# Two-layer perceiver: the expert layer computed on tokens sorted by expert, through HBM, instead of densely

## What was changed

The work is cut into 32 jobs, one layer of one group each: first layer 0 of all groups, then layer 1. The jobs fall into four parts of 8 groups (two halves in each layer). A job ends with the router: the top two experts and the gap of their logits. When the 8 jobs of a part have done that, one sort on PE and VectorE gives each of the 2 x 1024 token rows a place in a list ordered by expert, with every expert's stretch rounded up to 128 rows, at most 23 tiles. GpSimd scatters the normalised tokens to HBM with indirect transfers (16 of 128 rows in a part); then for each tile SyncE loads the weights of its expert (128 x 768 or 128 x 1156 f32) and its rows, PE transposes and multiplies, and the result is stored to HBM. After the part's last tile GpSimd gathers each job's two rows per token (16 indirect transfers a part) and VectorE adds them with their shares. Layer 1 of a group begins from that sum. Context and its projections are loaded and computed per job, so each context is loaded twice; the token state of all groups stays in SBUF. The scheduler has a fifth queue, SyncE's, and newly tuned priorities. The diff is cut to the expert part.

```diff
+NJ = 2 * NG
...
+PARTS = ((0, 0, 8), (0, 8, 16), (1, 0, 8), (1, 8, 16))
+NP = len(PARTS)
+PART_OF = {(l, g): p for p, (l, a, b) in enumerate(PARTS) for g in range(a, b)}
+PART_JOBS = [[NUMBER[l, g] for g in range(a, b)] for l, a, b in PARTS]
...
+def tiles_in(p):
+    return 2 * (PARTS[p][2] - PARTS[p][1]) + E_N - 1
+TILE0 = [sum(tiles_in(k) for k in range(p)) for p in range(NP + 1)]
+NT = TILE0[NP]
+GMAX = max(b - a for _, a, b in PARTS)
+NW, NX, NXT, NH, NTH, NY, NR = 5, 4, 3, 3, 2, 4, 2
+BLOB = (768, 1156)
...
+        "sort": ((PE, .7), (DVE, 2.7)), "scat": ((POOL, 1.1),), "gath": ((POOL, 1.1),), "mix": ((DVE, .6),),
...
+    def experts(p):
+        l, jobs = PARTS[p][0], PART_JOBS[p]
+        add("sort", p, 0, *[("route", n, 0, DVE) for n in jobs])
+        for n in jobs:
+                add("scat", n, m, ("sort", p, 0, DVE))
+        for t in range(tiles_in(p)):
+            q = TILE0[p] + t
+            def tile(back):
+                r = max(k for k in range(NP) if TILE0[k] <= q - back) if q >= back else 0
+                return r, q - back - TILE0[r]
+            def old(kind, back, e):
+                return [(kind, *tile(back), e)] if q >= back else []
+            def old_h(back):
+                if q < back:
+                    return []
+                r, m = tile(back)
+                return [("tup", r, m, step_parts("tup", r, m)[-1][0])]
+            add("wload", p, t, ("sort", p, 0, DVE), *old("tdown", NW, DVE))
+            add("xload", p, t, ("scat", jobs[-1], 1, POOL), *old("tT", NX, VACT))
+            add("tT", p, t, ("xload", p, t, SP), act=old("tup", NXT, PE))
+            slot = old("tdown", NH, PE)
+            add("tup", p, t, ("tT", p, t, VACT), ("wload", p, t, SP), act=old_h(NTH) if l == 0 else slot,
+                dve=slot)
+            add("tdown", p, t, ("tup", p, t, step_parts("tup", p, t)[-1][0]), dve=old("ystore", NY, SP))
+            add("ystore", p, t, ("tdown", p, t, DVE))
+        for n in jobs:
+                add("gath", n, m, ("ystore", p, tiles_in(p) - 1, SP), *([("mix", ENDS[END_AT[n] - NR], 0, DVE)] if END_AT[n] >= NR else []))
+            add("mix", n, 0, ("gath", n, 1, POOL), ("route", n, 0, VACT))
+            if l:
+                add("xstore", n, 0, ("mix", n, 0, DVE))
...
+                elif kind == "wload":
+                    q = TILE0[n] + m
+                    k = q % NW
+                    l = PARTS[n][0]
+                    sp.wait_ge(sort_step, SORT_N * n + SORT_N)
+                    wait(sp, y_done, q + 1 - NW)
+                    e = sp.value_load(expert[n][0:1, m:m + 1], min_val=0, max_val=E_N - 1)
+                    sp.dma_start(blob[k][:, 0:BLOB[l]],
+                                 blob_d[l][bass.ds(e, 1), :, :].rearrange("e p f -> (e p) f")).then_inc(blob_in[k], 16)
+                elif kind == "xload":
+                    q = TILE0[n] + m
+                    sp.wait_ge(rows_out[n], 32 * len(PART_JOBS[n]))
+                    wait(sp, xgT_done, q + 1 - NX)
+                    sp.dma_start(xg[:, q % NX, :], rows_d[n % 2][128 * m:128 * m + 128, :]).then_inc(xg_in[q % NX], 16)
+                elif kind == "ystore":
+                    q = TILE0[n] + m
+                    sp.wait_ge(y_done, q + 1)
+                    sp.dma_start(made_d[n % 2][128 * m:128 * m + 128, :], yt[:, q % NY, :]).then_inc(y_out[q % NY], 16)
+                elif kind == "xstore":
+                    sp.wait_ge(mix_step, 3 * END_AT[n] + 3)
+                    sp.dma_start(out_d[JOBS[n][1]], xall[:, JOBS[n][1], :]).then_inc(x_out, 16)
+            sp.wait_ge(x_out, NG * 16)
...
+                elif kind == "scat":
+                    p = PART_OF[l, g]
+                    pool.wait_ge(sort_step, SORT_N * p + 9)
+                    pool.wait_ge(rows_clear, 32)
+                    k = 2 * (g - PARTS[p][1]) + m
+                    pool.indirect_dma_start(out=rows_d[p % 2], out_offset=bass.IndirectOffsetOnAxis(ap=row[p][:, k:k + 1], axis=0),
+                                            in_=xnall[:, g, :], in_offset=None).then_inc(rows_out[p], 16)
+                elif kind == "gath":
+                    p = PART_OF[l, g]
+                    for k in range(NY):
+                        pool.wait_ge(y_out[k], 16 * len(range(k, TILE0[p + 1], NY)))
+                    e = END_AT[n]
+                    wait(pool, mix_step, 3 * (e - NR) + 3)
+                    k = 2 * (g - PARTS[p][1]) + m
+                    pool.indirect_dma_start(out=yb[:, e % NR, m, :], out_offset=None, in_=made_d[p % 2][0:128 * tiles_in(p), :],
+                                            in_offset=bass.IndirectOffsetOnAxis(ap=row[p][:, k:k + 1], axis=0)
+                                            ).then_inc(yb_in[e % NR], 16)
...
-                elif kind == "up":
-                    if m == 0:
-                        pe.wait_ge(xnT_done[s], at(i, l, 3, 3))
-                        if i == 0:
-                            pe.wait_ge(experts1_in if l else experts0_in, 16 * EXPERT_LOADS)
-                    wt = w13 if l == 0 else w1
+                elif kind == "sort":
+                    p, jobs = n, PARTS[n][2] - PARTS[n][1]
+                    pe.wait_ge(jscaled_done, 3 + NP)
+                    pe.wait_ge(route_step, route_at(max(PART_JOBS[p]) + 1))
+                    cols = E_N * jobs
+                    nc.tensor.matmul(ps[:, 0:cols], c("before"), either[p][:, :, :], start=True, stop=False)
+                    nc.tensor.matmul(ps[:, 0:cols], c("ones"), counted[p][:, 0:jobs, :], start=False, stop=True)
+                    nc.tensor.matmul(ps[:, cols:cols + E_N], c("ones"), counted[p][:, jobs, :], start=True,
+                                     stop=True).then_inc(full, 1)
+                elif kind == "tT":
+                    q = TILE0[n] + m
+                    pe.wait_ge(xg_in[q % NX], 16 * (q // NX) + 16)
+                    nc.tensor.transpose(ps[:, 0:128], xg[:, q % NX, :], ident).then_inc(full, 1)
+                elif kind == "tup":
+                    q = TILE0[n] + m
+                    pe.wait_ge(blob_in[q % NW], 16 * (q // NW) + 16)
+                    pe.wait_ge(xgT_done, q + 1)
                     for k in range(4):
-                        ins = nc.tensor.matmul(ps[:, k * 128:k * 128 + 128], wt[:, m, k * 128:k * 128 + 128],
-                                               xnT[s][:, :], start=True, stop=True)
+                        ins = nc.tensor.matmul(ps[:, k * 128:k * 128 + 128], blob[q % NW][:, k * 128:k * 128 + 128],
+                                               xgT[:, q % NXT, :], start=True, stop=True)
                     ins.then_inc(full, 1)
-                elif kind == "down":
-                    wt, nk = (w2a, 2) if l == 0 else (w2b, 4)
-                    semaphore, n, k = read(("up", s, l, m))
-                    pe.wait_ge(semaphore, i * n + k)
+                elif kind == "tdown":
+                    q = TILE0[n] + m
+                    nk = 4 if PARTS[n][0] else 2
+                    wait_h(pe, n, m)
                     for k in range(nk):
-                        ins = nc.tensor.matmul(ps[:, 0:128], HT[s][m % SLOTS][:, k * 128:k * 128 + 128],
-                                               wt[:, m, k, :], start=(k == 0), stop=(k == nk - 1))
+                        ins = nc.tensor.matmul(ps[:, 0:128], hT[:, q % NH, k * 128:k * 128 + 128],
+                                               blob[q % NW][:, 512 + 128 * k:640 + 128 * k], start=(k == 0), stop=(k == nk - 1))
                     ins.then_inc(full, 1)
...
+                elif kind == "tT":
+                    q = TILE0[n] + m
+                    wait_full(act, step)
+                    if q >= NXT:
+                        wait_full(act, ("tup", *tile(q - NXT)))
+                    nc.scalar.copy(xgT[:, q % NXT, :], ps[:, 0:128]).then_inc(xgT_done, 1)
...
+                    nc.vector.max(top8[s][:, :], logits).then_inc(route_step, 1)
+                    dve.wait_ge(route_step, base + 1)
+                    nc.vector.tensor_tensor(gap[:, n:n + 1], top8[s][:, 0:1], top8[s][:, 1:2],
+                                            ALU.subtract).then_inc(route_step, 1)
+                    nc.vector.max_index(at8[s][:, :], top8[s][:, :], logits).then_inc(route_step, 1)
+                    dve.wait_ge(route_step, base + 3)
+                    nc.vector.tensor_tensor(chosen[p][:, h, :, :], at8[s][:, 0:2].unsqueeze(2).broadcast_to((128, 2, E_N)),
+                                            c("iota8").rearrange("p (a e) -> p a e", a=2), ALU.is_equal).then_inc(route_step, 1)
+                    dve.wait_ge(route_step, base + 4)
...
+                elif kind == "tup":
+                    q = TILE0[n] + m
+                    if q >= NH:
+                        wait_full(dve, ("tdown", *tile(q - NH)))
+                    if PARTS[n][0] == 0:
+                        dve.wait_ge(th_done, q + 1)
+                        h = hT[:, q % NH, 0:256]
```

(172 more changed lines are left out.)

1003 lines of the change are left out of this document (482 added, 521 removed).

## The program it belongs to

```python
# layer 0, after a layernorm: hidden 256, gated (the two best of the two best groups of a softmax)
topk_w = topk_w / topk_w.sum(-1, keepdims=True)
# layer 1, after a layernorm: 128 -> 512 -> 128
top_vals, top_idx = jax.lax.top_k(flat_x @ W_router + b_router, 2)
router_weights = softmax(sparse_logits)          # over the chosen two
for e in range(8):
    h = jax.nn.relu(flat_x @ W1[e] + b1[e])
    y = h @ W2[e] + b2[e]
    w = router_weights[:, e] * any(top_idx == e)
    final_output = final_output + y * w[:, None]
```

## The kernel as it stood

| what | before |
|---|---|
| median of 3 runs | 1132.23 us |
| span of the profiled execution | 1131.3 us |
| PE busy | 1068.6 us (94%) |
| VectorE (DVE) busy | 816.9 us (72%) |
| ScalarE (ACT) busy | 768.2 us (68%) |
| GpSimd (POOL) busy | 510.8 us (45%) |
| chain that ended last | PE 61%, DVE 14%, ACT 12%, issue 4%, DMA 4%, POOL 3% |
| DMA moved | 30.19 MB, mean 27 GB/s; 230 and 258 GB/s in the first two fortieths |
| load of one group's context, 514 KB | 3.8 us from issue to landing |
| load of one group's tokens, 64 KB | 1.9 us from issue to landing |

### Profiler output for the unedited kernel

The page is one execution under the profiler, slowest core; times in us unless marked ns, Lnnn a source line. Parts: engine busy times, 40 slices in busy tenths (PEclk is TensorE's granted clock), DMA queues, the critical chain, the costliest instruction groups (busy, mean ns, idle before and its releaser), DMA issues.

```text
span 1131.3 us, 32601 instructions
## 1 busy us (share of the span) xinstructions
PE 1068.6 (94%) x11880; PEld 912.1 (81%) x11880; DVE 816.9 (72%) x2769; ACT 768.2 (68%) x2449; POOL 510.8 (45%) x714
## 2 busy tenths in 40 slices
PE   7596989999999999999999999999999999999898
PEld 5365978888878879788887888889888788888698
DVE  3354886777778876796778678686877767688675
ACT  5584377767586678759567875858757876866842
POOL 5357334246455345453542645344453444443430
PEclk9888999999999999999999999999999999999899
DMA  7720000000020000010000000001000000000000
GB/s 230 258 58 20 1 2 1 7 25 23 4 76 2 2 25 4 24 41 21 4 25 20 24 23 3 5 20 42 23 20 4 2 2 4 2 5 2 2 3 7
DMA packets 17739, 30.19 MB, mean 27 GB/s; under 512 B 2216, under 2 KB 14640, under 8 KB 16944
## 3 DMA queue, kind: packets, MB, share of 16 engines
q1 hardware_dynamic: 15280, 27.06, 7.7%
q10 hardware_dynamic: 2304, 1.05, 0.3%
HBM read 27.05 MB, written 1.05 MB: 25 GB/s over the span
## 4 chain that ended last, share of the span: by engine, by line
PE 61%; DVE 14%; ACT 12%; issue 4%; DMA 4%; POOL 3%; SPq 1%; DVEq 0%; ACTq 0%; POOLq 0%
PE bank L1008 13%; PE bank L1016 13%; PE bank L901 7%; PE bank L894 4%; ACT P L1056 4%; PE bank L914 4%; PE bank L976 3%; PE bank L868 3%; PE bank L861 3%; ACT PT L1067 3%; PE bank L993 2%; DVE P L1343 2%; DMA maskb<-mask_in 1%; ACT P L1059 1%; PE bank L982 1%
## 5 line engine op out<-in xcount | busy, mean ns | idle before, releaser
L1008 PE MATMUL bank<-xnT,w 128*128 128x128 f32 x2048 | 259.5, 278 | 0.9 <-DVE P L1346 0.6
L1008 PEld LDWEIGHTS bank<-xnT,w 128*128 128x128 f32 x2048 | 242.4, 193 | 7.1 <-issue 3.6
L1067 ACT COPY PT<-bank 128x512 f32<-128x512 f32 x256 | 151.1, 595 | 37.7 <-PE bank L901 36.2
L901 PE MATMUL bank<-cst,P 128*128 128x128 f32 x1024 | 156.9, 282 | 3.4 <-ACT P L1059 1.5
L1056 ACT ACTIVATE P<-P,nmax 128x257 f32<-128x257 f32 x256 | 131.9, 517 | 29.9 <-DVE nmax L1215 29.3
L901 PEld LDWEIGHTS bank<-cst,P 128*128 128x128 f32 x1024 | 116.3, 144 | 31.0 <-issue 16.7
L1059 ACT ACTIVATE P<-bank,nmax 128x257 f32<-128x257 f32 x256 | 124.4, 500 | 21.9 <-DVE nmax L1219 21.4
L1016 PE MATMUL bank<-w2b,P 128*128 128x128 f32 x1024 | 131.5, 276 | 1.6 <-DVE P L1353 1.6
L1215 DVE CUSTOM_DVE_ANT_0 P<-bank,maskb,mscale 128x257 f32<-128x257 f32 x256 | 113.6, 480 | 24.1 <-PE bank L894 22.7
L1016 PEld LDWEIGHTS bank<-w2b,P 128*128 128x128 f32 x1024 | 122.2, 192 | 3.9 <-issue 2.3
L1363 DVE SCALAR_TENSOR_TENSOR xs<-bank,comb,xs 128x128 f32<-128x128 f32 x256 | 87.4, 342 | 45.4 <-PE bank L1016 40.9
(11 more groups left out here) (134 smaller groups left out, 2248.8 us busy)
## 6 DMA issues: line engine op xcount, KB each, us to landing
ctxT<-ctx_in SPq DMA_DIRECT2D x16, 514.0 KB, 3.8
maskb<-mask_in SPq DMA_DIRECT2D x64, 128.5 KB, 2.8
w<-w_in SPq DMA_DIRECT2D x2, 2048.0 KB, 8.4
w2b<-w2b_in SPq DMA_DIRECT2D x1, 2048.0 KB, 13.9
wsq<-wsq_in SPq DMA_DIRECT2D x1, 1032.0 KB
xin<-x_in SPq DMA_DIRECT2D x16, 64.0 KB, 1.9
w2a<-w2a_in SPq DMA_DIRECT2D x1, 1024.0 KB, 11.1
out<-xs ACTq DMA_DIRECT2D x16, 64.0 KB, 1.6
```

Of the source, the lines that this page charges most:

```text
L901: ins = nc.tensor.transpose(ps[:, k * 128:k * 128 + 128], P[s][:, 2 * m + k // 2, (k % 2) * 128:(k % 2) * 128 + 128], ident)
L1008: ins = nc.tensor.matmul(ps[:, k * 128:k * 128 + 128], wt[:, m, k * 128:k * 128 + 128], xnT[s][:, :], start=True, stop=True)
L1067: nc.scalar.copy(PT[:, place, m % 2 * 512:m % 2 * 512 + 512], ps[:, :]).then_inc(pt_done[s], 1)
```

## Timing with the edit

The edit saved 9.6% of the run time.

The changed kernel takes 1024.84 us in the median of four runs (1021.21 to 1029.13), against 1132.55 us for the kernel before beside it: ratio 0.9044, 95% interval 0.9003 to 0.9084. It is 108 us faster, a little over half of the 202 us that were forecast, and lies above the forecast range.

What follows compares the result with a forecast made beforehand. The prediction took PE to set the time of the kernel before. For the changed kernel it summed 200 us start, 640 us middle and 100 us last part to 940 us, less some overlap: 930 us, range 875 to 1000.

Steps and rivals of the forecast that it cites:

- What bounds it before: Kernel before, 600 to 900 us: PE sets the time, busy 294.16 of 300 us, with 61% of the chain.
- The saving on PE: Expert products: 463.1 us fall to 166, 297 us leave PE, some 15 return; PE busy about 785 us.
- First 8 jobs in 200 us: Start of the changed kernel: first 8 jobs have no expert work to fill gaps, about 200 us, start included.
- middle in 640: Between start and last part: 24 jobs (454 us of PE) and 69 tiles (150 us), PE 93 to 95% busy, 640 us.
- The serial end, near 100 us: Last part, no attention beside it: 23 tiles x 2.3 us plus about 45 us of latencies, near 100 us.
- The 10 us of overlap that it took off at the seams: Where start, middle and end meet: some overlap, taking the sum from 940 to 930 us.
- GpSimd and HBM in the middle: Middle: 128 indirect transfers of 1.1 us put GpSimd near 650 us; about 45 MB of weight loads should not bound it.
- The way to 1150 us: Transfers of 4 us stalling streams, or tiles awaiting weights: over 50 us more waiting per part, about 1150 us; slower given 0.05.

## Looking back

### Why the prediction was wrong

**The main cause of the outcome.** After the change the time is the attention of three streams, whose steps wait for one another across the engines in a fixed order, plus a serial end; PE's amount of work does not set it. With all expert work taken out of the changed kernel and its order kept, it still took 888.78 us of 1024.84, PE idle for a fifth of it, and the attention ended at 868 us instead of 888. With five of eight experts taken out of the kernel before and its order kept, it took 1131.76 us, no less than the 1133.67 us of the whole kernel beside it. In both runs PE's clock fell too (mean 0.902 and 0.906, against 0.943 and 0.983 of the kernels they were cut from), so waits and slower PE steps together hold the time, and no run tells their shares apart. The change gains no more than 108 us because 868 us of attention stay, its expert work between the attention steps adds 20, and the stretch behind the last sort, which follows the last attention, takes 132: the last part's scatter, 23 tiles and gather, and what was left of the third part, two tiles and 16 gathers. Where the 108 us come from is only partly shown. 68 us also came in the kernel before, from three of eight experts and an order made anew. That the tiles are tied to no stream fits the low price of 67 of the 92, 20 us, but no run tied them to one.

**What bounds it before: wrong.** The prediction read 294 of 300 us of matmul busy time, from 600 to 900 us, as PE setting the time. The run of the kernel before without five of its eight experts, order kept, says otherwise: 624 PE records fewer in that stretch, 49 us of busy time less, and no gain. A busy share of 98% can be work that fills waits. The Trainium skill, Perfetto Trace Analysis, section Identifying the Most-Contended Engine, says that matmul busy time is no good measure of how near PE is to its limit, since matmuls are pipelined, and to judge by the share of peak arithmetic and the busy share of the weight loads instead. The trace agrees as far as the matmul share goes, as 98% here was no limit; the weight loads were busy 251 of the same 300 us, 84%, and no run shows whether that is the better gauge.

**The saving on PE: sized wrong.** The prediction took 297 us off PE's busy time by the mean cost of the dense products, put 15 us back, and came to 785 us. Busy time fell by 219 us, to 849. The gap of 64 us has two halves. The busy times of all PE groups add up to 1262.5 us before and 1009.2 after: a fall of 253 us, 29 less than the forecast 282. The tiles' products took 183 us instead of 166, and the 92 transposes 22.6 us, 0.25 each, where about 0.15 had been taken without a row for it. The other 34 us are overlap: the groups' times overlap where one group's matmuls follow on another's, so those 1262.5 us are only 1068.6 us of busy time, and 253 us of groups were worth 219. The clock is mixed into both halves. Its mean fell from 0.983 to 0.943 as PE got more idle time; busy time times mean clock, a rough measure since the mean also covers idle stretches, gives 1050 us before and 801 after, where 785 us at 0.983 would be 772. By this estimate about half of the miss is the lower clock.

**First 8 jobs in 200 us, middle in 640: together 48 us short.** This is the step in which the wrong reading of PE came into the time: the prediction packed 24 jobs and 69 tiles into the middle with PE 93 to 95% busy. The middle ran at 90%, and the last sort, the end of the attention, stood at 888 us, not at 840. Attention alone, with no tile beside it, kept PE 80 to 82% busy, and the first sort came at 265 us with PE busy 226 us up to there, the same as in the kernel before over the same 265 us. The estimate for the start took eight jobs by themselves; by then ten jobs' exponentials were done, since three streams share the time.

**The serial end, near 100 us: 33 us short.** The prediction gave the last part 23 tiles of 2.3 us and 45 us of latencies. The end took 132 us. A tile took 3.3 us, which is 23 us more in all, and scatter and gather 28 us each, 11 us more together; the scatter is 16 transfers at a pitch of 1.26 us, with five gathers of the third part between them and the landing behind. With the indirect transfers left out and the order kept the kernel took 982.42 us, some 30 us of the gain behind the last sort. With the last part's weight loads left out it took 1010.63 us, so loads of 578 KB do slow these tiles, by 0.55 us each, which the prediction had excluded for the middle and not looked at here. The 10 us of overlap that it took off at the seams didn't show. These three, 48, 33 and 10 us, are the whole of the miss: 1020.6 us of the profiled execution against 930.

**GpSimd and HBM in the middle: about right.** The prediction let neither the indirect transfers nor the weight loads bound the middle. With the transfers left out the attention ended about 10 us earlier, and with the tiles' loads and products gone as well, another 10. GpSimd was busy 635 us, against a forecast of 650.

**The way to 1150 us** that it named, indirect transfers of 4 us on GpSimd or tiles that wait for weights in every part, didn't come. A transfer kept GpSimd busy for about 1 us, and the middle, where 67 of the 92 tiles lie, cost 20 us more than attention alone. A price of the weight loads was measured only in the last part.

What stays open: how much of the 40 us between the kernel before with three of eight experts and a new order (1065.2 us) and the changed kernel (1024.84 us) is the cut into layers and halves, and how much the priorities, which the changed kernel has tuned for itself and the other had not. Nor did any run tell what would let the attention run closer: more streams weren't tried.

### What to carry to other kernels

Take an engine at 98% for the limit only if taking work from it, order kept, makes the kernel faster; ask this before pricing a saving at its full busy time, and look at the granted clock when it doesn't. Work that can lie in the gaps of other chains can be cheap there, as 67 tiles for 20 us were here; then the last portion of it, which has no gaps to lie in, is most of what it costs. In a kernel with tuned static orders a change of size must be judged with the order kept and with it made anew: here leaving out five of eight experts was worth nothing (2 us, within the noise) with the order kept and 68 us with it made anew.

### What the runs showed that was not expected

- The order alone moves these kernels by tens of us: without the indirect transfers 982.42 us with the order kept and 1035.51 with it made anew; attention alone 888.78 kept and 860.03 anew.
- The granted clock follows the gaps: 1.00 between 600 and 900 us before, 0.93 in the same stretch with five of eight experts left out and the order kept, PE being busy 245 instead of 294 us there. PE got slower when it was given less to do, and part of the saved busy time went back: the records that both kernels share took 858 us instead of 799.
- The interval that the profile shows for an indirect transfer on GpSimd, about 1 us, is not its duration: the 64 scatters landed 3.6 us after their issue in the median. The Trainium skill, Perfetto Trace Analysis, section DMA Instruction — SWDGE (GPSIMD), says that the profiler ends such an instruction when its descriptors are written and not when the data has moved, and the two numbers agree with that.
